# Conv and attention chain on one core: 64-column tiles, a new order, zero products in the tail, and four depthwise taps on TensorE

**Profile.** The page is one execution under the profiler, slowest core; times in us unless marked ns, Lnnn a source line. Parts: engine busy times, 40 slices in busy tenths (PEclk is TensorE's granted clock), DMA queues, the critical chain, the costliest instruction groups (busy, mean ns, idle before and its releaser), DMA issues.

```text
span 319.5 us, 6533 instructions
## 1 busy us (share of the span) xinstructions
PE 292.0 (91%) x2438; PEld 176.6 (55%) x2438; DVE 213.2 (67%) x423; ACT 192.7 (60%) x399; POOL 56.0 (18%) x139
## 2 busy tenths in 40 slices
PE   8869899999999999999999999799999999868734
...
PEclk9996999999999999999999999999999999999995
...
DMA packets 3054, 4.93 MB, mean 15 GB/s; under 512 B 336, under 2 KB 2768, under 8 KB 2896
## 3 DMA queue, kind: packets, MB, share of 16 engines
...
...
## 4 chain that ended last, share of the span: by engine, by line
PE 74%; DVE 10%; DMA 5%; ACT 4%; issue 3%; POOL 2%; SPq 1%; DVEq 0%; POOLq 0%; ACTq 0%
PE ps_cv L467 20%; PE ps_pair L544 10%; PE ps_yb L427 7%; PE ps_pair L413 5%; PE ps_ma L374 4%; PE ps_ma L398 3%; DMA sb_par<-in_par 3%; PE ps_pair L499 3%; PE ps_mb L509 3%; DVE sb_wt L830 2%; PE ps_pair L564 2%; DVE sb_dw_acc L871 2%; PE ps_mb L520 2%; PE ps_pair L531 2%; PE ps_mb L553 2%
## 5 line engine op out<-in xcount | busy, mean ns | idle before, releaser
L830 DVE TENSOR_TENSOR sb_wt<-ps_yb,sb_xe 128x512 f32<-128x512 f32 x144 | 94.1, 686 | 36.6 <-PE ps_xb L422 35.4
L467 PE MATMUL ps_cv<-sb_wt,sb_w_x 128*64 128x256 f32 x576 | 81.1, 392 | 0.6 <-DVE sb_wt L830 0.5
L669 ACT ACTIVATE sb_xe<-ps_xb 128x512 f32<-128x512 f32 x72 | 42.9, 595 | 14.3 <-PE ps_xb L422 14.2
L467 PEld LDWEIGHTS ps_cv<-sb_wt,sb_w_x 128*64 128x64 f32 x576 | 34.4, 136 | 26.2 <-issue 12.6
L544 PE MATMUL ps_pair<-sb_y_pad,sb_par 64*128 64x256 f32 x320 | 37.5, 383 | 0.4 <-ACT sb_ff_g L752 0.4
L967 POOL TENSOR_TENSOR sb_parts<-sb_hat,sb_parts 128x256 f16<-128x256 f32 (+2 forms) x40 | 24.3, 640 | 75.3 <-ACT sb_parts L639 75.3
L544 PEld LDWEIGHTS ps_pair<-sb_y_pad,sb_par 64*128 64x128 f32 x320 | 30.6, 184 | 6.6 <-issue 2.9
L871 DVE SCALAR_TENSOR_TENSOR sb_dw_acc<-sb_z_pad,sb_par,sb_dw_acc 128x256 f32<-128x256 f32 x56 | 26.2, 507 | 11.6 <-ACT sb_dw_acc L721 7.5
L427 PE MATMUL ps_yb<-sb_hats,sb_sel 32*128 32x512 f16 x144 | 30.2, 388 | 1.6 <-DVE sb_wt L830 1.5
L422 PE MATMUL ps_xb<-sb_hats,sb_sel 32*128 32x512 f16 x72 | 28.1, 391 | 0.1
L974 POOL TENSOR_SCALAR sb_sc<-sb_mv 128x1 f32<-128x1 f32 x16 | 4.3, 270 | 131.2 <-DVE sb_mv L865 75.0
...
## 6 DMA issues: line engine op xcount, KB each, us to landing
...
```

The costliest lines, as they stand in the source:

```text
L467: mm = nc.tensor.matmul(cv[C * b:C * (b + 1), 0:PIX], w_x[n % 2][:, b, h, k, :], wt_of(n, k, h)[:, PIX * b:PIX * (b + 1)], start=(k == 0 a ...
L669: nc.scalar.activation(xe[t % XE][:, :], xb[:, :], ACT.Copy).then_inc(ev("xe_ok"), 1)
L830: nc.vector.tensor_tensor(wt_of(n, k, h)[:, :], yb[h][:, :], xe[t % XE][:, :], ALU.mult)\
```

**Old kernel.**

- device time, median of 3: 318.79 us (318.0 to 320.42)
- profiled execution, its own time / span: 321.36 us / 319.5 us
- TensorE matmul busy: 292.0 us (91%)
- VectorE, ScalarE, GpSimd busy: 213.2, 192.7, 56.0 us
- TensorE share of the chain that ended last: 74%

**Task.**

```python
# L0: channel attention
attn = softmax(einsum('bcn,bdn->bcd', q, k) / sqrt(c)); x = x + einsum('bcd,bdn->bcn', attn, v)
# L1: 3x3 convolution gives offsets and a mask; deformable 3x3 convolution (bilinear samples), batch norm, relu
# L2: pixel attention
x = x + wp @ softmax(q^T k / sqrt(c)) v
# L3: layer norm, 3x3 depthwise convolution, four gated 5-tap scans, fuse, add; layer norm, gated feed-forward, add
y = conv_depthwise(_ln2d(x, ln1_w, ln1_b), dw_w) + dw_b
o = sum(scan1d(y, d) * sigmoid(gate(y, d)) for d in ('lr', 'rl', 'tb', 'bt'))
x = x + fuse(o); z = ff1(_ln2d(x)); a, g = split(z); return x + ff2(a * sigmoid(g))
```

**Patch.** The products that used all 128 columns of the array (`prep`, `qk`, `mix`, `x1`, `off_t`, `tr0` to `tr2`, `qk2`, `v2`) are each issued as two of 64 columns, one after the other. `at` and `off_t` become plain products with the identity. The value weights of `mix` are now contracted over 128 rows, of which 64 are zero. All four orders in `PLAN` are new. In the tail TensorE also multiplies zeros (`hot`). For pairs 7 and 8, taps 5 to 8 of the depthwise convolution are products with diagonal matrices, which GpSimd builds once; VectorE adds their sum.

```diff
-WARM = {1: 5, 2: 2, 3: 5, 4: 1, 5: 3, 6: 2, 7: 3, 8: 3, 9: 3, 10: 3, 11: 3, 12: 3}
+HOT = {1: 3, 2: 3, 3: 3, 4: 2, 5: 5, 6: 8, 7: 7, 8: 4}
+LAST = (7, 8)
+DW_PE = 5
+WARM = {1: 5, 2: 2, 3: 5, 4: 1, 5: 3, 6: 2, 7: 3}
 PLAN pe, the start:
-warm.1 qk.1 warm.2 attn.1 warm.3 at.1 warm.4 mix.1 warm.5 x1.1 warm.6 prep.1 off.1 warm.7 off_t.1 qk.2 attn.2 wx0.1
+warm.1 warm.2 qk.1 attn.1 warm.3 at.1 warm.4 mix.1 warm.5 x1.1 off.1 prep.1 off_t.1 qk.2 wx0.1 attn.2 wx2.1 qk.3
 PLAN pe, the tail:
-scan.6 qk2.8 logit.8 fuse.6 v2.8 et0.8 gate.7 et1.8 ff.6 av.8 scan.7 ff2.6 gate.8 fuse.7 scan.8 ff.7 fuse.8 ff.8 ff2.7 ff2.8
+ff2.5 scan.6 qk2.8 dwp.7 logit.8 fuse.6 hot.1 hot.2 v2.8 hot.3 et0.8 gate.7 et1.8 hot.4 av.8 scan.7 dwp.8 ff.6 fuse.7
+gate.8 hot.5 scan.8 ff2.6 hot.6 fuse.8 ff.7 hot.7 ff2.7 ff.8 hot.8 ff2.8
 PLAN dve, the tail:
-x3.8 st1.8 u.6 dw2.8 dw3.8 dw4.8 dw5.8 dw6.8 dw7.8 dw8.8 y.8 prod.7 out.6 x4.7 st2.7 prod.8 x4.8 st2.8 u.7 out.7 u.8 out.8
+x3.8 st1.8 dw3.8 dw2.8 dw4.8 prod.7 dwp.8 y.8 u.6 x4.7 st2.7 out.6 prod.8 x4.8 st2.8 u.7 out.7 u.8 out.8
...
+            def hot(n):
+                once(pe, n, 1, ev("xe_ok"), PAIRS * TAPS)
+                for _ in range(HOT[n]):
+                    for t in range(2):
+                        nc.tensor.matmul(xb[C * t:C * (t + 1), :], idle[:, C * t:C * (t + 1)], idle[:, :], start=True, stop=True)
...
                 for h in range(HALVES):
-                    mm = nc.tensor.matmul(mb[:, 2 * P * h:2 * P * (h + 1)], x_in[n % 2][:, P * h:P * (h + 1)],
-                                          part("qk_w"), start=True, stop=True)
+                    for t in range(2):
+                        mm = nc.tensor.matmul(mb[columns_of(t), 2 * P * h:2 * P * (h + 1)],
+                                              x_in[n % 2][:, P * h + C * t:P * h + C * (t + 1)],
+                                              part("qk_w"), start=True, stop=True)
...
-                nc.tensor.matmul(mb[:, 0:PIX], mix[:, :], x_in[n % 2][:, :], start=True, stop=True)\
-                    .then_inc(ev("x1_mm"), 1)
+                for t in range(2):
+                    mm = nc.tensor.matmul(mb[columns_of(t), 0:PIX], mix[:, columns_of(t)], x_in[n % 2][:, :],
+                                          start=True, stop=True)
+                mm.then_inc(ev("x1_mm"), 1)
...
-                                mm = nc.tensor.transpose(bk[:, at:at + P], parts[:, 2 * h + b, 4 * g:4 * g + 4, :, :],
-                                                         ident16)
+                                for t in range(2):
+                                    mm = nc.tensor.transpose(bk[columns_of(t), at:at + P],
+                                                             parts[:, 2 * h + b, 4 * g + 2 * t:4 * g + 2 * (t + 1), :, :],
+                                                             ident16)
...
+            def dw_products(n):
+                once(pe, n, LAST[0], ev("diag_ok"), 1)
+                pe.wait_ge(ev("z_ok"), n)
+                pe.wait_ge(ev("hats_ok2"), PAIRS)
+                if n > LAST[0]:
+                    pe.wait_ge(ev("dw_step1"), dw_count(n - 1, DW_PE))
+                for t in range(DW_PE, TAPS):
+                    for i in range(2):
+                        rows = slice(C * i, C * (i + 1))
+                        mm = nc.tensor.matmul(ma[rows, 0:PIX], dw_diag[:, t, rows], dw_source(t), start=(t == DW_PE),
+                                              stop=(t == TAPS - 1))
+                mm.then_inc(ev("dwp_mm"), 1)
...
+            def dw_products(n):   # VectorE
+                dve.wait_ge(ev("dw_step1"), dw_count(n, DW_PE - 2))
+                dve.wait_ge(ev("dwp_mm"), n - LAST[0] + 1)
+                nc.vector.scalar_tensor_tensor(out=dw_acc[1][:, :], in0=ma[:, 0:PIX], scalar=1.0, in1=dw_acc[1][:, :],
+                                               op0=ALU.mult, op1=ALU.add).then_inc(ev("dw_step1"), 1)
```

More of the change, by code:

```diff
@@ L56 @@
-    "dve": """
[L57 to L76, removed]
@@ new lines @@
+    "pe": """
+        warm.1 warm.2 qk.1 attn.1 warm.3 at.1 warm.4 mix.1 warm.5 x1.1 off.1 prep.1 off_t.1 qk.2 wx0.1 attn.2 wx2.1 qk.3
+        warm.6 warm.7 wx1.1 at.2 tr0.1 mix.2 sp_first.1 x1.2 tr1.1 sp0.1 wx2.2 tr2.1 attn.3 sp1.1 off.2 sp2.1 at.3
+        off_t.2 s0a.1 s0b.1 mix.3 sp3.1 s1a.1 s1b.1 s2a.1 s2b.1 sp4.1 wx0.2 x1.3 sp5.1 s3a.1 s3b.1 s4a.1 s4b.1 s5a.1
+        qk.4 sp6.1 tr0.2 wx1.2 sp7.1 tr1.2 attn.4 s5b.1 s6a.1 sp8.1 tr2.2 s6b.1 s7a.1 wx2.3 sp0.2 off.3 sp1.2 at.4 s7b.1
+        off_t.3 mix.4 s8a.1 s8b.1 x1.4 wx0.3 sp2.2 qk.5 wx1.3 s0a.2 s0b.2 s1a.2 sp3.2 s1b.2 qk2.1 sp4.2 tr0.3 s2a.2
+        s2b.2 s3a.2 sp5.2 tr1.3 s3b.2 s4a.2 attn.5 sp6.2 logit.1 tr2.3 s4b.2 sp7.2 off.4 v2.1 sp8.2 s5a.2 s5b.2 off_t.4
+        s6a.2 sp0.3 at.5 s6b.2 s7a.2 s7b.2 s8a.2 s8b.2 mix.5 wx0.4 sp1.3 et0.1 s0a.3 s0b.3 sp2.3 et1.1 wx1.4 av.1 sp3.3
+        s1a.3 qk2.2 wx2.4 sp4.3 tr0.4 s1b.3 s2a.3 sp5.3 logit.2 tr1.4 sp6.3 x1.5 s2b.3 s3a.3 s3b.3 s4a.3 s4b.3 s5a.3
+        v2.2 s5b.3 sp7.3 et1.2 s6a.3 s6b.3 et0.2 sp8.3 tr2.4 s7a.3 av.2 sp0.4 s7b.3 s8a.3 s8b.3 sp1.4 gate.1 off.5 sp2.4
+        scan.1 off_t.5 qk2.3 sp3.4 wx1.5 s0a.4 fuse.1 wx2.5 sp4.4 wx0.5 s0b.4 s1a.4 v2.3 logit.3 sp5.4 s1b.4 s2a.4 s2b.4
+        s3a.4 s3b.4 s4a.4 s4b.4 s5a.4 sp6.4 ff.1 et1.3 sp7.4 tr0.5 gate.2 ff2.1 sp8.4 s5b.4 s6a.4 et0.3 sp0.5 tr1.5 av.3
+        s6b.4 s7a.4 qk.6 s7b.4 s8a.4 s8b.4 attn.6 sp1.5 scan.2 sp2.5 qk2.4 s0a.5 s0b.5 tr2.5 at.6 logit.4 mix.6 sp3.5
+        s1a.5 x1.6 s1b.5 s2a.5 fuse.2 off.6 wx2.6 sp4.5 off_t.6 wx1.6 v2.4 s2b.5 sp5.5 ff.2 et0.4 s3a.5 s3b.5 s4a.5
+        s4b.5 s5a.5 ff2.2 sp6.5 wx0.6 et1.4 sp7.5 tr0.6 av.4 gate.3 tr1.6 s5b.5 qk.7 sp8.5 scan.3 sp0.6 attn.7 s6a.5
+        s6b.5 s7a.5 s7b.5 s8a.5 s8b.5 fuse.3 sp1.6 gate.4 at.7 s0a.6 s0b.6 qk2.5 sp2.6 scan.4 mix.7 sp3.6 tr2.6 s1a.6
+        s1b.6 x1.7 ff.3 sp4.6 off.7 ff2.3 s2a.6 off_t.7 s2b.6 sp5.6 wx0.7 s3a.6 v2.5 s3b.6 s4a.6 qk.8 wx1.7 sp6.6 attn.8
+        s4b.6 s5a.6 wx2.7 sp7.6 tr0.7 at.8 logit.5 sp8.6 tr1.7 s5b.6 mix.8 s6a.6 s6b.6 s7a.6 tr2.7 x1.8 sp0.7 s7b.6
+        off.8 et0.5 off_t.8 sp1.7 et1.5 s8a.6 s8b.6 av.5 wx0.8 fuse.4 sp2.7 wx2.8 qk2.6 wx1.8 sp3.7 s0a.7 s0b.7 s1a.7
+        sp4.7 logit.6 v2.6 sp5.7 s1b.7 s2a.7 s2b.7 s3a.7 s3b.7 sp6.7 tr0.8 s4a.7 s4b.7 s5a.7 s5b.7 s6a.7 sp7.7 et1.6
+        ff.4 et0.6 sp8.7 tr1.8 av.6 sp0.8 tr2.8 s6b.7 s7a.7 s7b.7 sp1.8 gate.5 s8a.7 ff2.4 s8b.7 sp2.8 scan.5 sp3.8
+        s0a.8 s0b.8 s1a.8 qk2.7 sp4.8 s1b.8 s2a.8 s2b.8 sp5.8 logit.7 fuse.5 sp6.8 s3a.8 s3b.8 v2.7 s4a.8 s4b.8 s5a.8
+        s5b.8 s6a.8 sp7.8 ff.5 s6b.8 s7a.8 sp8.8 et1.7 gate.6 et0.7 sp_last.8 s7b.8 av.7 s8a.8 s8b.8 ff2.5 scan.6 qk2.8
+        dwp.7 logit.8 fuse.6 hot.1 hot.2 v2.8 hot.3 et0.8 gate.7 et1.8 hot.4 av.8 scan.7 dwp.8 ff.6 fuse.7 gate.8 hot.5
+        scan.8 ff2.6 hot.6 fuse.8 ff.7 hot.7 ff2.7 ff.8 hot.8 ff2.8
@@ new lines @@
+    """,
+    "act": """
+        attn.1 at.1 mix.1 off.1 prep.1 halve.1 abs.1 tanh.1 wx0.1 attn.2 high.1 wx2.1 at.2 tr0.1 mix.2 wx1.1 xe0.1 tr1.1
+        xe1.1 tr2.1 xe2.1 attn.3 off.2 at.3 xe3.1 mix.3 xe4.1 abs.2 wx2.2 tanh.2 xe5.1 wx0.2 high.2 xe6.1 xe7.1 tr0.2
+        xe8.1 tr1.2 wx1.2 tr2.2 xe0.2 attn.4 xe1.2 off.3 at.4 mix.4 xe2.2 wx2.3 abs.3 tanh.3 wx0.3 xe3.2 relu.1 high.3
+        xe4.2 xe5.2 q2.1 tr0.3 k2.1 wx1.3 xe6.2 tr1.3 xe7.2 attn.5 tr2.3 xe8.2 exp0.1 off.4 xe0.3 v2.1 at.5 xe1.3 exp1.1
+        relu.2 mix.5 tanh.4 abs.4 xe2.3 et0.1 wx0.4 xe3.3 et1.1 wx1.4 high.4 xe4.3 xe5.3 wx2.4 q2.2 k2.2 tr0.4 xe6.3
+        ln1.1 dw.1 exp0.2 exp1.2 xe7.3 v2.2 tr1.4 et1.2 xe8.3 et0.2 xe0.4 xe1.4 tr2.4 relu.3 xe2.4 gate.1 off.5 xe3.4
+        ln1.2 dw.2 scan.1 q2.3 k2.3 wx1.5 tanh.5 xe4.4 wx2.5 abs.5 wx0.5 xe5.4 ln2.1 xe6.4 v2.3 exp0.3 exp1.3 high.5
+        xe7.4 ff.1 et1.3 xe8.4 tr0.5 xe0.5 et0.3 gate.2 xe1.5 relu.4 ln1.3 dw.3 tr1.5 xe2.5 attn.6 scan.2 q2.4 k2.4 at.6
+        xe3.5 mix.6 tr2.5 xe4.5 exp0.4 exp1.4 off.6 wx2.6 xe5.5 ln2.2 wx1.6 tanh.6 v2.4 abs.6 ff.2 et0.4 xe6.5 high.6
+        xe7.5 et1.4 wx0.6 tr0.6 xe8.5 gate.3 xe0.6 ln1.4 dw.4 scan.3 attn.7 xe1.6 xe2.6 relu.5 at.7 gate.4 tr1.6 q2.5
+        k2.5 xe3.6 ln2.3 scan.4 mix.7 xe4.6 tr2.6 ff.3 off.7 xe5.6 xe6.6 abs.7 tanh.7 v2.5 wx0.7 high.7 wx1.7 xe7.6
+        attn.8 wx2.7 xe8.6 tr0.7 at.8 xe0.7 tr1.7 mix.8 tr2.7 exp0.5 exp1.5 xe1.7 off.8 et0.5 xe2.7 et1.5 relu.6 abs.8
+        wx0.8 wx2.8 xe3.7 q2.6 tanh.8 k2.6 xe4.7 wx1.8 high.8 xe5.7 ln1.5 xe6.7 dw.5 exp0.6 exp1.6 ln2.4 v2.6 xe7.7
+        tr0.8 xe8.7 et1.6 et0.6 xe0.8 tr1.8 ff.4 xe1.8 xe2.8 tr2.8 gate.5 relu.7 ln1.6 dw.6 xe3.8 scan.5 xe4.8 xe5.8
+        q2.7 k2.7 xe6.8 exp0.7 exp1.7 xe7.8 v2.7 ln2.5 ff.5 xe8.8 et1.7 et0.7 gate.6 relu.8 ln1.7 dw.7 scan.6 q2.8 k2.8
+        exp0.8 v2.8 exp1.8 et0.8 et1.8 gate.7 ln1.8 dw.8 ln2.6 scan.7 ff.6 gate.8 scan.8 ln2.7 ff.7 ln2.8 ff.8
@@ new lines @@
+    """,
+    "dve": """
+        qk.1 a_max.1 a_norm.1 x1.1 dist.1 qk.2 hat.1 a_max.2 hat_y.1 a_norm.2 low.1 qk.3 x1.2 w0a.1 w0b.1 a_max.3 w1a.1
```

(90 more changed lines are left out.)

12 lines of the change are left out of this document (8 added, 4 removed).

**Effect.** The edit saved 4.6% of the run time.

The kernel takes 304.49 us (median, 303.41 to 304.95) where the kernel before takes 318.7: ratio 0.954, 95% interval 0.949 to 0.959. The profiled execution took 303.41 us, its span is 301.6 us, 17.9 us under that of before. That is more than the 14.2 us between the medians: the profiled execution of before, 321.36 us, lies above its median. In what follows medians take every execution, and ratios leave out those more than 1.5% above the fastest of their kernel.

What follows compares the result with a forecast made beforehand. TensorE was taken to bound the kernel from about 40 to 280 us, with chains of small dependent steps at both ends. Minus 7 (TensorE), 1.2 (taps), roughly 1 (clock) and about 1 (start) made minus 10: 309 us, range 302 to 317.

Steps and rivals of the forecast that it cites:

- The TensorE sum: Whole kernel: the 64-column products, at the rates of products already tiled so, save TensorE 7 us.
- three lines: Lines 364, 488 and 357, split in two: 5.8 to 4.5, 5.7 to 4.2, 3.7 to 2.1 us; 4.4 us less.
- The other products: Other full-width float32 products (QK, q2 and k2, bias columns, off transpose): about 3 us more saved, an estimate.
- The new order: All engines: named for waits of its own in the slower case, and for the earlier offset convolution at the start.
- any TensorE time saved there: From about 40 to 280 us, where TensorE bounds the kernel: its savings should come off the span.
- The float16 transposes: Transposes on TensorE, 0.083 us each: as two halves of half the width they were called even.
- The strongest way to slower: Added instructions cost full slots, 320 half transposes 21 us not 13.3, plus new waits: about 323 us; slower by over 1% 0.08.
- Four VectorE taps gone from the tail: Last pair's chain: four of seven taps leave, one addition comes, 1.2 us less, part perhaps lost behind pair 7's product.
- The zero products: Tail: they fill TensorE's idle time and should hold the clock, about half speed in the last slice; roughly 1 us less.
- The start: Offset convolution no longer stands behind the weight preparation, which waits for the large parameter load: about 1 us less.

**Why the prediction was right, and where its steps were not.**

The forecast was faster by 10 us to 309 us, range 302 to 317; 304.49 us was measured. The direction held and the time lay in the range, but the sum missed its largest term and three of its terms were mis-sized.

**Main cause.** TensorE bounds the stretch between the end of pair 1's sampling and the end of pair 8's: it was busy 211.1 of 215.1 us there before and 200.4 of 201.8 after. That stretch lost 13.3 us with the same products in it, save two short steps that the new order moved out. The order did most of it: with the new order (and the tail's extra products) but full-width products the kernel took 310.16 us, 9.3 us less than before; with the 64-column products in the old order it was about 5 us faster (ratio 0.984). Part of both gains is one mechanism: TensorE loses about 0.1 us whenever the next product uses the array in another tile shape. 72 one-element products in the shape of their neighbours cost 0.9 us together; the same products in another shape cost 12.0 us more, 0.099 us for each of 121 added changes. Over the whole middle 66 fewer changes at 0.10 us are 6.6 of the 13.3 us, and TensorE stood idle 2.7 us less. What inside a change takes the time was not isolated. The profiled executions, one of each kernel, in us:

| | before | tiling alone | order alone | both |
|---|---|---|---|---|
| start / middle / tail | 56.6 / 215.1 / 47.8 | 53.4 / 210.3 / 50.2 | 52.8 / 207.0 / 48.0 | 52.2 / 201.8 / 47.6 |
| TensorE idle in the middle | 4.1 | 5.4 | 1.1 | 1.4 |
| changes of shape in the middle | 244 | 195 | 221 | 178 |
| granted clock, start / tail | 0.94 / 0.93 | 1.00 / 0.88 | 1.00 / 1.00 | 1.00 / 1.00 |

The clock was at full speed throughout the middle in all four, so nothing of the middle's gain is the clock's.

**The TensorE sum, minus 7 us from the rates of the split products.** The size was nearly right by luck, the reason was not. The prediction took the rate of products that were already tiled and expected 4.4 us from three lines. Those went 5.8 to 5.2, 5.7 to 5.0 and 3.7 to 3.5 us, 1.5 us in all. The mean of a long group is not that of a short one: at 128 columns an instruction takes 17.4 / 288 = 0.060 us in the offset convolution, 36 in a row, and 5.0 / 64 = 0.078 us in the split line that has 8 together. The other products were to give 3 us more. In the new order, wide against split, QK, q2 and k2 went from 19.3 to 17.2 us, but the two float32 transposes, which became products with the identity, from 2.3 to 3.4 and from 2.6 to 3.6 us. What the tiling is worth, 5.7 us (in the new order the kernel takes 310.16 us with full-width products and 304.49 with split ones), came mostly at the borders: 43 fewer changes of shape in the middle are 4.3 us of the 5.2 us by which the middle is shorter. In the trace before, eight sampling instructions took 1.02 us ahead of a full-width product and 0.87 us after ahead of one of their own shape. The Trainium skill says in "TensorEngine Tiling (Array Packing)", "Key Properties", that changing the tiling mode drains TensorE; these runs agree that a change costs time, 0.10 us each, and do not show whether it is a drain.

**The new order, taken as nearly free of effect.** This is the step that failed: "any TensorE time saved there" was sought only in the products that the diff rewrites, while the order was named only as a possible source of waits. It was worth about 9 us by the medians. In the profiled executions it shortened the middle by 8.1 us, and four pieces come to about that: TensorE stood idle 3.0 us less (the longest wait before was 1.7 us for an input pair's load), 23 changes of shape went (2.3 us at 0.10), two steps moved out of the stretch (about 0.6 us each by the busy time of their groups), and the sampling products stand in 53 runs in place of 80, where each border costs 0.06 us even if the shape stays (1.6 us). The last two are estimates. The unchanged sampling group fell from 81.1 to 75.1 us by the order alone. The longest waits of TensorE in the middle, before and then with order and tiling:

```profile
engine line waited for: us in total, times, longest us
PE ps_mb L333 <- DMA sb_x_in<-in_x: 1.7, 1, 1.7
PE ps_pair L413 <- ACT sb_w_x L659: 0.6, 1, 0.6
PE ps_cv L467 <- DVE sb_wt L830: 0.5, 1, 0.5
PE ps_yb L427 <- DVE sb_wt L830: 0.3, 1, 0.3
```
```profile
engine line waited for: us in total, times, longest us
PE ps_pair L484 <- ACT sb_w_x L747: 0.3, 1, 0.3
PE ps_yb L498 <- DVE sb_wt L918: 0.2, 1, 0.2
```

**The float16 transposes, even.** Right for the group: 13.3 us wide, 13.7 us split. But going back to wide ones cost 1.4 us (305.9 us), though the group itself is no dearer wide; the 18 changes of shape that this adds in the middle would be 1.8 us.

**The strongest way to slower, a full slot for each added instruction.** It did not happen: 320 half transposes took 13.7 us and not 21, and 72 products more cost only 0.9 us.

**Four VectorE taps gone from the tail, minus 1.2 us.** Not seen. From the last relu to the end it is 47.8 us before and 47.6 after; pair 8's gate product starts 296.9 - 271.7 = 25.2 us behind that relu before and 279.9 - 254.0 = 25.9 us after. The diagonal products themselves stand on the chain now, behind the scan of pair 7, and the gate product of pair 8 starts only behind the feed-forward of pair 6 and its step on ScalarE. The chain of after, start us, us, what:

```profile
270.79 4.68 PE ps_pair L632 x40
275.47 1.88 PE ps_ma L608 x16
277.35 1.14 PE ps_pair L652 x8
278.49 0.02 issue
278.51 0.07 ACT sb_ff_a L839
278.58 0.52 issue
279.10 0.69 ACT sb_ff_g L840
279.79 0.14 issue
279.92 1.17 PE ps_pair L619 x8
```

Before, VectorE's seven taps were the chain of this stretch, with 2.88 us; now TensorE is, and 1.9 us of products took the place of the taps. The kernel with these taps alone put back was not tried.

**The zero products, roughly minus 1 us.** They held the clock, but the time did not follow: without them the granted clock falls at the end and the last two groups of products take 1.55 and 1.12 us in place of 1.13 and 0.65. But the kernel without them took 304.66 us, the same as with them (304.49). A fall of the clock can cost more where it comes earlier: with the tiling alone, without zero products, it fell from 291 to 294 us and again from 305 us on, and the tail was 2.4 us longer than before.

**The start, about minus 1 us.** About right where the clock is the same. The offset convolution of pair 1 starts at 11.9 us, and at 13.1 us with the tiling in the old order; pair 1's sampling ends at 52.2 and at 53.4 us, both at full clock, 1.2 us apart. A term that was missed lies beside it: before, the clock fell near 26 to 33 us (0.66 mean in 24 to 34), and the start took 56.6 us. Of the 4.4 us to 52.2, the order has 1.2 by that comparison and the tiling 0.6 (52.8 us with the new order and full-width products); some 2.6 us are then the clock, an estimate from one execution of each kernel. So part of the order's gain, of which 3.8 us lie in the start of the profiled executions, is the clock's. Its fall also varies between executions of the kernel before: 317.64 us at a mean clock of 0.990 and 321.95 at 0.970.
